# Scores by fp32 strips instead of bf16 parts in a fused decoder layer

## The diff under test

Q and K stay in fp32 in natural layout (`QN`, `KN`), four heads of each of four 32-row strips. `K4` and `Q4` hold four copies, each with all rows but one head of every strip at zero; K4 is filled by four DMAs into cleared memory, Q4 by a GpSimd multiply with a 0/1 selector. A score step `n` now issues, for two strips, the scores of step n and, for the other two, the transposed scores of step n-1. The masks are added as products of 64 rows and 64 columns per head in two turns. Row maxima, their transposes and their subtraction go by step instead of by batch. Fillers go from 65 to 29, W_o comes by its own loads, and the orders of all engines are written anew (only part of TensorE's is shown).

```diff
-Q_PARTS = (0, 0, 0, 1, 1, 2)
-K_PARTS = (0, 1, 2, 0, 1, 0)
+STRIP = P // G
+MAX_PARTS = 2
...
-        QPARTS = sb("QPARTS", [P, 3, B * S], BF16)
-        KPARTS = sb("KPARTS", [P, 3, B * S], BF16)
-        QS = sb("QS", [P, HL, B * S], BF16)
-        KS = sb("KS", [P, HL, B * S], BF16)
+        QN = sb("QN", [P, B * S])
+        KN = sb("KN", [P, B * S])
+        Q4 = sb("Q4", [P, B, G, S])
+        K4 = sb("K4", [P, B, G, S])
...
+            def spread_k(j):
+                sp.wait_ge(k4_clear, 1)
+                sp.wait_ge(kn_ready, 1)
+                sp.dma_start(K4[j:P:G, :, j, :], KN[j:P:G, :].rearrange("p (b s) -> p b s", b=B)).then_inc(k4_in, 16)
...
+            def spread_q(b):
+                pool.wait_ge(qn_ready, b + 1)
+                pool.wait_ge(sel_ready, 1)
+                pool.tensor_tensor(Q4[:, b], QN[:, row(b)].unsqueeze(1).broadcast_to([P, G, S]),
+                                   SEL[:].unsqueeze(2).broadcast_to([P, G, S]), ALU.mult).then_inc(q4_ready, 1)
...
+            def mask_keys(n, turn):
+                b = n // 2
+                if turn == 0:
+                    pe.wait_ge(mbt_ready, 1 if b == 0 else 2)
+                    pe.wait_ge(max_done, n)
+                else:
+                    pe.wait_ge(half_keys, n)
+                for e in range(2):
+                    at = half((e + turn) % 2)
+                    mm = pe.matmul(by_key(bank[e])[:, :, at], MBT[at, row(b)],
+                                   IB[at, at].unsqueeze(1).broadcast_to([P // 2, G, P // 2]),
+                                   start=(turn == 0), stop=False, skip_group_check=True)
...
+            def score(b, r):
+                for e in range(2):
+                    at = strip(2 * r + e)
+                    mm = pe.matmul(bank[e][:], QN[at, row(b)], K4[at, b].rearrange("p j k -> p (j k)"),
+                                   start=False, stop=True, skip_group_check=True)
+                mm.then_inc(s_done, 1)
+
+            def score_T(b, r):
+                for e in range(2):
+                    at = strip(2 * r + e)
+                    pe.matmul(bank[2 + e][:], KN[at, row(b)], Q4[at, b].rearrange("p j q -> p (j q)"),
+                              start=False, stop=False, skip_group_check=True)
+
+            def scores(n):
+                if n < 2 * B:
+                    b, r = divmod(n, 2)
+                    pe.wait_ge(qn_ready, b + 1)
+                    if n == 0:
+                        pe.wait_ge(k4_in, 16 * G)
+                    score(b, r)
+                if n >= 1:
+                    b, r = divmod(n - 1, 2)
+                    pe.wait_ge(q4_ready, b + 1)
+                    score_T(b, r)
...
-            project_q(0)
-            add_carry(2)
-            add_conv(2)
-            less_q(0, 0)
+            project_q(0)
+            project_v()
+            turn_masks(1)
+            turn_x(2)
+            keep_warm(1, 'start')
+            mask_first()
+            scores(0)
+            turn_x2(1)
+            add_carry(2)
+            mask_queries(1, 0)
+            project_q(1)
+            add_conv(2)
+            mask_keys(1, 0)
+            mask_queries(1, 1)
+            mask_keys(1, 1)
+            turn_max(0, 0)
+            scores(1)
+            less_max(0, 0)
+            turn_x(3)
```

More of the change, by code:

```diff
@@ L258, in batches, with strip, half @@
             return slice(first * S, end * S)
-        bq, bk = BQK[:, 0:1], BQK[:, 1:2]
-        def half(e):
-            return slice(e * TILE, (e + 1) * TILE)
+        def strip(i):
+            return slice(i * STRIP, (i + 1) * STRIP)
+        def half(i):
+            return slice(i * P // 2, (i + 1) * P // 2)
         def blocks(a):
@@ L276, in load, with load_wo @@
                 sp.dma_start(dst, src).then_inc(arrived, 16)
[L278 to L291, removed]
+            def load_wo(r):
+                load(WO[half(r), :],
+                     late.rearrange("(j r n) c -> r j n c", j=G, r=2)[r, :, :, 3 * D:4 * D + 3], wo_in)
+            def spread_k(j):
+                sp.wait_ge(k4_clear, 1)
+                sp.wait_ge(kn_ready, 1)
+                sp.dma_start(K4[j:P:G, :, j, :], KN[j:P:G, :].rearrange("p (b s) -> p b s", b=B)).then_inc(k4_in, 16)
             def store(b):
@@ L304, in _ @@
             load(LATE_SB[:], late, late_in)
+            load(BQK[:], late.rearrange("(m i) c -> i m c", i=G)[:, :, 4 * D:4 * D + 2], bias_in)
             load(CTXT[:], ctx, ctx_in)
+            load(MI[:], mask, mask_in)
+            load_wo(0)
             load(WF[:], wf, wf_in)
[L307 to L329, removed]
+            load_wo(1)
+            spread_k(0)
+            spread_k(1)
+            spread_k(2)
+            spread_k(3)
             store(0)
@@ L575, in take_xT, with take_q @@
                 act.activation(XT[:, row(b)], xT_ps, ACT.Identity).then_inc(xt_ready, 1)
[L577 to L585, removed]
-                act.wait_ge(q_less, 2 * n + 2)
-                act.activation(QPARTS[:, 2, batches(*Q_GATHERS[n])], q_ps[n], ACT.Identity, bias=bq).then_inc(qp3_ready, 1)
+            def take_q(b):
+                act.wait_ge(q_done, b + 1)
+                act.activation(QN[:, row(b)], q_ps[b], ACT.Identity, bias=bq).then_inc(qn_ready, 1)
             def take_weights(side):
@@ L687, in _ @@
             take_q(1)
[L688 to L689 removed]
+            take_x1(2)
+            take_mT(0, 0)
+            weights_abs(0)
+            weights_abs(1)
+            exps(0, 0, 0)
+            exps(0, 0, 1)
+            take_mT(0, 1)
+            exps(0, 1, 0)
+            exps(0, 1, 1)
             take_x1(3)
             take_xT(2)
[L692 to L697 removed]
@@ L1071, in _ @@
             clear_k()
+            turns()
             stats1(0)
@@ L1122, in _ @@
+            stats2(1)
+            aggregate2(1)
+            aggregate1(3)
+            weights_scale()
+            eps2(1)
+            eps1(3)
+            weights_inverse()
+            turn_back(2)
+            norm2(1)
+            scan(2)
+            turn_forward(2)
+            selector()
+            maxima(0, 0)
+            max_first(0, 0)
+            max_second(0, 0)
+            stats2(2)
+            norm1(3)
             aggregate2(2)
             eps2(2)
-            weights_max()
+            maxima(0, 1)
@@ L1125, in _ @@
+            norm2(2)
+            turn_back(3)
+            max_first(0, 1)
+            max_second(0, 1)
+            scan(3)
+            turn_forward(3)
+            maxima(1, 0)
+            max_first(1, 0)
             stats2(3)
-            norm2(2)
+            max_second(1, 0)
+            weights_here(2, 0)
+            maxima(1, 1)
+            weights_magic(1)
             aggregate2(3)
+            max_first(1, 1)
             eps2(3)
+            max_second(1, 1)
             norm2(3)
-            maxima(0, 0)
@@ L1148, in _ @@
             invert_sums(0)
             normalise(0)
+            stats3(0)
+            max_first(2, 0)
+            aggregate3(0)
+            max_second(2, 0)
+            maxima(2, 1)
+            quantise_x(0, 0)
+            eps3(0)
+            quantise_x(0, 1)
+            max_first(2, 1)
+            quantise_x(0, 2)
             invert_sums(1)
+            max_second(2, 1)
+            quantise_x(0, 3)
             normalise(1)
-            stats3(0)
-            aggregate3(0)
+            scale_x(0)
@@ L1177, in _ @@
+            quantise_x(1, 2)
+            gated(0)
+            quantise_x(1, 3)
+            hidden(0)
             quantise_x(1, 4)
-            quantise_x(0, 6)
+            quantise_h(0, 0)
+            quantise_x(1, 5)
+            scale_x(1)
+            quantise_x(1, 6)
             stats3(2)
-            quantise_x(1, 5)
+            scale_h(0)
             aggregate3(2)
             eps3(2)
-            scale_x(1)
+            weights_here(2, 3)
             quantise_x(2, 0)
+            quantise_h(0, 1)
@@ L1242, in _, with keep_warm @@
         def _(pe):
-            def keep_warm(n, when, b=0):
-                if when == 'queries turned':
-                    pe.wait_ge(xt_ready, b)
-                if when == 'weights taken':
-                    pe.wait_ge(xt_ready, B)
-                    pe.wait_ge(wd_ready, NT)
-                if when == 'scores done':
-                    pe.wait_ge(exp_done, NG * B)
-                spare = bank[7] if when in ('queries turned', 'weights taken') else bank[2]
+            def keep_warm(n, when):
+                if when == 'start':
+                    spare = bank[2]
+                elif when == 'queries turned':
+                    pe.wait_ge(qn_ready, B)
+                    spare = bank[7]
+                elif when == 'x1 taken':
+                    pe.wait_ge(x1_ready, B)
+                    spare = bank[6]
+                else:
+                    pe.wait_ge(x2_ready, B - 1)
+                    spare = bank[4]
                 for _ in range(n):
@@ L1282, in turn_x2 @@
```

(181 more changed lines are left out.)

561 lines of the change are left out of this document (226 added, 335 removed).

## The computation

```python
x = x + phazor_conv(layernorm(x))          # causal convolution by a decaying complex exponential
def xattn(q, k, v, mask, ...):             # q = layernorm(x), k = v = ctx
    qh = split_heads(q @ Wq.T + bq); kh = split_heads(k @ Wk.T + bk); vh = split_heads(v @ Wv.T + bv)
    scores = einsum('bhqd,bhkd->bhqk', qh, kh) / sqrt(DK)
    scores = where(mask == 0, -1e9, scores)
    out = einsum('bhqk,bhkd->bhqd', softmax(scores), vh)
    return merge_heads(out) @ Wo.T + bo
x = x + xattn(layernorm(x), ctx, ctx, mask, ...)
def ffn(x):                                # every operand rounded to FP4 in blocks of 16
    h = silu(fp4_linear(x, w_gate)) * fp4_linear(x, w_up)      # 352 wide
    return fp4_linear(h, w_down)
x = x + ffn(layernorm(x))
```

## Where the time went without the edit

| | us |
|---|---|
| median of 2 runs (73.67 to 75.05) | 74.36 |
| the profiled execution | 74.53 |
| its span on the slowest core | 72.7 |
| spans of the 8 cores | 70.6 to 72.7 |
| TensorE busy, 590 instructions | 64.5 (89%) |
| VectorE busy, 171 | 52.4 (72%) |
| ScalarE busy, 109 | 42.0 (58%) |
| GpSimd busy, 50 | 30.1 (41%) |

### Its profile

The page is one execution under the profiler, slowest core; times in us unless marked ns, Lnnn a source line. Parts: engine busy times, 40 slices in busy tenths (PEclk is TensorE's granted clock), DMA queues, the critical chain, the costliest instruction groups (busy, mean ns, idle before and its releaser), DMA issues.

```text
span 72.7 us, 1703 instructions; the slowest of 8 cores (70.6 to 72.7 us)
## 1 busy us (share of the span) xinstructions
PE 64.5 (89%) x590; PEld 36.3 (50%) x590; DVE 52.4 (72%) x171; ACT 42.0 (58%) x109; POOL 30.1 (41%) x50
## 2 busy tenths in 40 slices
PE   2997999999999069999999999999998999999940
PEld 0323386497333033545465775565563455647730
DVE  3989998998688205772975299698889997968210
ACT  3478055655739508277536697687548747332581
POOL 7992463069606688000099830303004248370000
PEclk9999999999999999999999999999999999999999
DMA  0989732753201341100000000000000000010111
GB/s 2 210 175 259 234 127 72 207 167 82 46 17 39 71 111 36 36 9 0 0 0 9 0 0 0 0 9 0 0 0 0 0 5 5 0 36 0 36 44 37
DMA packets 4969, 3.78 MB, mean 52 GB/s; under 512 B 1856, under 2 KB 4416, under 8 KB 4960
## 3 DMA queue, kind: packets, MB, share of 16 engines
q1 hardware_dynamic: 4752, 3.54, 19.0%
q0 software_dynamic: 64, 0.07, 0.3%
q10 hardware_dynamic: 144, 0.07, 0.3%
HBM read 1.83 MB, written 0.26 MB: 29 GB/s over the span
## 4 chain that ended last, share of the span: by engine, by line
PE 69%; POOL 6%; ACT 6%; SPq 6%; DMA 4%; issue 2%; ACTq 2%; DVE 1%; POOLq 0%; DVEq 0%
PE bank L1254 13%; SPq L291 6%; PE bank L1367 4%; PE bank L1402 4%; PE pair L1345 4%; DMA QS<-QPARTS 4%; PE bank L1371 3%; PE bank L1461 3%; PE bank L1481 3%; PE pair L1349 3%; PE bank L1383 3%; POOL QS L375 2%; POOL VZ L363 2%; PE bank L1479 2%; ACTq L70 2%
## 5 line engine op out<-in xcount | busy, mean ns | idle before, releaser
L1254 PE MATMUL bank<-filler 128*128 128x512 bf16 x65 | 19.6, 409 | 1.4 <-POOL filler L340 1.4
L950 DVE TENSOR_REDUCE NM<-pair 128x8 f32<-128x1024 f32 x8 | 9.8, 1224 | 6.3 <-PE pair L1349 6.3
L345 POOL TENSOR_TENSOR RS<-VE,neg_half 128x1 f32<-128x1 f32 x12 | 6.8, 567 | 16.0 <-DVE VE L838 15.9
L606 ACT ACTIVATE PT<-bank 128x512 f32<-128x512 f32 x16 | 8.8, 594 | 4.3 <-PE bank L1383 4.3
L1254 PEld LDWEIGHTS bank<-filler 128*128 128x128 bf16 x65 | 6.9, 109 | 6.4 <-issue 2.6
L1345 PE MATMUL pair<-MB,IB 128*128 128x512 bf16 x16 | 4.8, 380 | 2.5 <-DMA QS<-QPARTS 2.4
L406 POOL TENSOR_TENSOR q_w_sum<-q_w_norm,q_w_magic 128x384 f32<-128x384 f32 x2 | 1.8, 912 | 8.1 <-DVE q_w_magic L915 8.1
L1367 PE MATMUL bank<-IB,MB 128*128 128x512 bf16 x16 | 4.8, 381 | 0.0
L427 POOL TENSOR_TENSOR HQ<-q_h_norm,q_h_minus_scale 128x352 f32<-128x352 f32 x3 | 2.8, 928 | 3.9 <-DVE q_h_norm L1017 3.9
L1402 PE MATMUL bank<-PT,VZ 128*32 128x128 f32 x96 | 3.5, 278 | 0.0
L1371 PEld LDWEIGHTS bank<-QS,KS 64*128 64x128 bf16 x64 | 1.8, 94 | 3.4 <-issue 3.4
(11 more groups left out here) (193 smaller groups left out, 165.1 us busy)
## 6 DMA issues: line engine op xcount, KB each, us to landing
KS<-KPARTS SPq DMA_DIRECT2D x6, 128.0 KB, 2.3
WF<-wf SPq DMA_DIRECT2D x1, 560.0 KB, 7.1
QS<-QPARTS SPq DMA_DIRECT2D x6, 64.0 KB, 2.0
LATE_SB<-late SPq DMA_DIRECT2D x1, 329.5 KB, 5.2
QS<-QPARTS SPq DMA_DIRECT2D x10, 32.0 KB, 2.0
CTXT<-ctx_t SPq DMA_DIRECT2D x1, 256.0 KB, 5.9
MI<-mask SPq DMA_DIRECT2D x1, 256.0 KB, 7.2
y<-OUT SPq DMA_DIRECT2D x4, 64.0 KB, 1.8
```

The costliest lines, as they stand in the source:

```text
L345: pool.tensor_tensor(rs[b][:], ve[b][:], neg_half[:], ALU.pow).then_inc(rs_done, 1)
L606: act.activation(PT[b % 2][r][e][:], bank[2 + e][:], ACT.Exp, scale=SCALE).then_inc(exp_done, 1)
L950: dve.tensor_reduce(NM[b][:].rearrange("p (e r j) -> p r e j", e=2, r=2)[:, r], pair[:].rearrange("p e (j k) -> p e j k", j=G), AX_X, ALU. ...
L1254: pe.matmul(spare[:], filler[:, 0:P], filler[:], start=True, stop=True)
```

## Timing with the edit

Run time went up by 7.5%.

The changed kernel takes 79.52 us (median of 11 runs, 79.22 to 79.87), the kernel before 74.87 us in the same comparison: ratio 1.075, 95% interval 1.069 to 1.081, slower. A kernel has slower runs, in which some cores show a lower clock, and ratios and intervals here compare the other runs, so they aren't the quotients of the medians. On core 3, whose mean clock was 0.996 and 1.000 in the two profiled executions, the span went from 70.7 to 76.3 us, 5.6 us more. The eight spans are 76.3 to 77.5 us in the changed kernel and 70.6 to 72.7 us in the kernel before.

The account below looks back on a forecast made before the run. Attention was taken as bound by a late start, then by a full TensorE. 8 - 5 - 3.0 + 3.4 + 2.4 - 1.4 = 4.4 us gained, perhaps half a microsecond more from FFN overlap: predicted 69.6 us, range 66.0 to 74.5.

Parts of the forecast that it names:

- Scores start near 18 instead of 26 us, 8 us earlier: Start of attention: without gathers of Q, batch 0's scores need one Q copy and K4, so they start 8 us earlier.
- the sign: Whole kernel: predicted faster, by over 2% with chance 0.70, within 2% 0.13, slower by over 2% 0.17.
- 5 us of other work moves behind the start: TensorE: convolution, norm and Q projection of later batches now stand between scores, costing 5 us.
- Four strips cost 1.03 instead of 0.66 us: Score matmuls: four overlapping fp32 strips cost about 1.03 instead of 2 x 0.33 us, 3.0 us more over eight steps.
- strongest way to the other side: Score matmuls: 32-row fp32 strips run in pairs, adding 8.2 us, about 77.8 us in all; no separate chance given.
- Half-row masks save 3.4 us: Attention masks: two half-row tiles cost half of 2 x 0.43 us, 3.4 us less.
- Eight fillers leave the full stage, 2.4 us less: TensorE in attention: eight fillers of about 0.30 us each leave the stage where it is full, 2.4 us less.
- weaker rival: FFN part: TensorE, with less than half of its fillers, is granted less clock; no size or separate chance given.
- GpSimd's Q multiplies should hide, VectorE gets 1.4 us more: GpSimd's four Q multiplies fit its 42 us idle time; at the end, VectorE's extra small maxima operations cost about 1.4 us.

## Afterwards

### Why the prediction was wrong: score time on a ring, and a start that wasn't late

The prediction was 69.6 us, faster; measured were 79.5 us against 74.9.

**The main cause of the longer time** is that each attention step is a closed ring, scores, row maxima, masks, scores again, all on one pair of PSUM banks, and the fp32 scores lengthened it. The steps, from one start of VectorE's row maxima to the next, went from 2.3 to 2.6 us to 3.5 us and more. In the shortest one, 3.47 us instead of 2.33, the scores are 1.07 us instead of 0.33. With all fp32 score matmuls cut from 512 to 256 columns and every wait left in place, six of seven steps were 0.43 us shorter and a core at full clock ended at 73.4 us instead of 76.3, against 70.7 us in the kernel before: 2.9 us of the 5.6 us lost are measured. For the whole 0.74 us that the ring's scores grew by, the same price gives an estimate of 2.9 x 0.74 / 0.43 = 5.0 us, and that is an upper bound, since TensorE's own order becomes the limit before so much is won (below).

**"Scores start near 18 instead of 26 us, 8 us earlier": wrong, the largest error, and the step on which the sign hung.** The wait for a gather until 26.04 us was batch 1's. Batch 0's first row maxima already started at 20.3 us in the kernel before, and all four batches' convolution was then done. In the changed kernel they start at 19.9 us on three cores and at 20.9 to 21.1 us on five, with two batches' convolution still to come. The step read the last wait of the chain as the first of its kind, without looking at when VectorE's maxima began. An earlier start would have counted in full: all eight cores took 56.4 us from the first maxima to the end, whenever they began.

**"5 us of other work moves behind the start": right in kind, too large in size, and not the whole of it.** From the starts of successive matmuls of one core, convolution, transposes and Q projections took TensorE about 3.8 us between the first and the last maxima instead of 0.8 us. The stretch itself grew from 20.0 to 29.7 us, and what follows it shrank from 30.5 to 26.8 us: parts of the weighted values, the output projection and the FFN moved into it, and the transposes of the maxima, now one a step, took 1.0 us more.

**"Four strips cost 1.03 instead of 0.66 us": right as TensorE's time, wrong as a price.** The strips did overlap four at a time, 1.07 us, so the prediction's strongest way to the other side, strips that run in pairs, didn't happen; the kernel got slower by another way. The sum counted throughput, old scores of both kinds against new ones. Before, the maxima waited for 0.33 us of scores, and the transposed ones ran beside the maxima; now the maxima wait for the full 1.07 us. With only the transposed scores halved, the steps stayed within 0.02 us in six of seven cases although TensorE had 1.2 us less to do in them, so its volume alone wasn't their limit. But it is the next limit, close behind: TensorE was busy for 27.20 of these 29.66 us, and with only the maxima's scores cut to 192 columns the kernel gained just 1.4 us.

The Trainium skill, TensorEngine Tiling (Array Packing), section Key Properties, says that different tiles can load weights and multiply in parallel. The trace agrees for the multiplying: the matmuls of the four 32-row strips started at 31.28 and 31.30 us and were over together.

**"Half-row masks save 3.4 us": wrong.** With whole masks put back the kernel took 79.3 us, no more than 79.5, and TensorE was busy for 0.6 us more from the first to the last maxima. Why so little is saved wasn't taken apart; the second turn's wait for the first is the likely reason.

**"Eight fillers leave the full stage, 2.4 us less": about right as TensorE's time.** Seven with 2.2 us lay between the first and the last maxima before, none after. It can have bought little where the ring set the steps. What the fillers do for the clock wasn't tested by putting any back. Two of the experiments show what is at stake: with half of the score columns, and with the output projection moved behind the scores, single cores fell to the 1.2 GHz level between the steps and were 6 to 7 us longer in the profiled executions (79.9 against 73.4 us, 85.0 against 78.1 us). In the changed kernel itself the clock fell only in the opening (0.955 mean on some cores), at no visible cost: the spans of 76.3 us are of cores at 1.000 and at 0.955 alike. So the prediction's weaker rival, lost clock in the FFN part, isn't the cause of the 5.6 us.

**"GpSimd's Q multiplies should hide, VectorE gets 1.4 us more": missed the contention.** VectorE got 4.8 us more busy time. Its operations on 8 columns, 0.17 us by themselves, took 0.78 to 0.92 us when a GpSimd operation on the weights ran, and ended with it. With those GpSimd operations cut to an eighth VectorE was busy 3.2 us less (up to half a microsecond of it by two operations of its own that were cut with them) and the kernel took 78.3 us, 1.2 us less, of which 0.9 us lie behind the first maxima. The Trainium skill, SBUF — State Buffer, section SBUF: two separate sides, calls the port pair that the two engines share an exclusive lock for a VectorE operation that is in a two-port mode or has two SBUF inputs (the latter only against a GpSimd operation that reads SBUF), so that "the other fully blocks". The trace agrees with the blocking: the 0.85 us operation ran from 22.33 us and the GpSimd one from 22.31 us for 0.84 us. That operation has a single input, and whether it ran in a two-port mode no trace shows. The Q multiplies weren't taken away by themselves.

**With the sizes found, the sum turns round.** From the starts of successive matmuls, the scores took TensorE 3.3 us more, the masks 0.9 us less and the fillers 2.0 us less between the first and the last maxima. In place of the predicted terms that is 0.4 - 3.0 - 3.3 + 0.9 + 2.0 - 1.4 = -4.4 us, an estimate, against the 5.6 us lost on that core. The early start (7.6 us) and the masks (2.5 us) are the terms that were far off. The other terms' errors are about 2 us or less each, partly against one another; what makes the last 1.2 us wasn't taken apart.

**What stays open** is how the 5.6 us divide. Between 2.9 us, measured, and 5.0 us, estimated, belong to the scores and about 1 us to GpSimd, but no run showed that the two may be added: halved scores, small weights and the later output projection together gave 73.6 to 74.8 us on full-clock cores, and the later projection costs time itself. In the shortest step another 0.40 us was added between the maxima and the scores, and no run removed it. The last three steps (4.8, 5.3, 4.7 us) hold the output projections of batches 0 and 1 with their transposes, and these share a bank with the maxima's transpose of the batch two later; moving the projection behind the scores shortened one step by 1.6 us and lengthened the next two by 3.0 us. Whether the maxima's transpose in a bank of its own would free them wasn't tried.

### What to carry to other kernels

When producer and consumer share a buffer that isn't doubled, write the ring down and add up its parts, wait by wait; a matmul that is cheap in throughput (overlapping strips) is charged there with its full length. Before a gain is put on an earlier start, find when the consumer first ran in the trace, not when the last wait of that kind ended. And less work or a longer wait between TensorE's steps may cost the clock on some cores only, which a slowest-core metric shows in full.

### What the runs showed of the hardware that was not expected

- Four fp32 matmuls of 32 rows and 512 columns, on four strips and four banks, took 1.07 us together and at 256 columns 0.66 us: 0.41 us for 256 columns at full clock (0.43 us in the steps' intervals), and some 0.2 us that don't shrink with the columns.
- Two bf16 mask products of 64 rows and 256 columns, in different halves of the rows, added 0.11 us to the chain where they followed others of their kind (and 0.22 to 0.29 us where they didn't), but the program makes a second product into the same bank wait for the first, and the kernel with two such turns (79.5 us) was no faster than with one whole product (79.3 us).
- VectorE operations of 0.17 us took up to 0.92 us beside a GpSimd `tensor_tensor` of 384 columns, while the row maxima, which read PSUM, kept their 1.22 us beside a GpSimd multiply of 512 columns.
- Less TensorE work made the kernel slower: 83.8 us with half of the score columns, as the granted clock of single cores fell to 0.5. On core 4 the three 5 us windows from 40 us on had 0.60, 0.50 and 0.54, while core 3 of the same execution stayed at 1.00.
